# A 1 MB weight load issued eight heads earlier, and nine more dummy products in a fused attention and expert kernel

## What was changed

The load of `Ws_up` (1 MB, to `sup_raw`) is issued ahead of the copies of head 6 in place of head 14. `FILLS` has nine more entries at slots that exist (there are 94): two at 1, two at 31, two at 32, one at 33, one at 66, one at 67. The entries above 93, which were never used, are dropped, and the list is sorted.

```diff
 WARM = 20
-FILLS = (18, 4, 3, 0, 19, 6, 4, 15, 17, 3, 7, 13, 55, 60, 71, 189, 126, 238, 219, 257, 161, 243)
+FILLS = (0, 1, 1, 3, 3, 4, 4, 6, 7, 13, 15, 17, 18, 19, 31, 31, 32, 32, 33, 55, 60, 66, 67, 71)
 ROWS_AT = (4, 7)
 SMALL_LD = 8
-SUP_LD = 14
+SUP_LD = 6
 EXP_LD = 16
```

## The program it belongs to

```
x = x + tanh(g_xattn) * xattn(layernorm(x), ctx, ctx)
x = x + tanh(g_ffn)   * moe(layernorm(x))

xattn: 8 heads per batch entry; a head is 32 of the 256 sequence rows of q, k and v
  qk  = einsum('bdm,bdn->bmn', qh, kh) / sqrt(32)      # 512 x 512 per head
  ret = einsum('bmn,bcn->bcm', softmax(qk), vh)
moe: 6 routed experts (512 -> 256 gated by silu -> 512), top 6 of 8 router
  columns, and one shared block silu(x @ Ws_up + bs_up) @ Ws_down + bs_down
```

## The kernel as it stood

| | before |
|---|---|
| time, median of 3 runs | 230.49 us |
| profiled execution: time, span of its slowest core (core 0) | 230.32 us, 227.6 us |
| spans of the eight cores | 222.7 to 227.6 us |
| TensorE busy, core 0 | 210.9 us (93%) |
| VectorE, ScalarE, GpSimd busy, core 0 | 122.3, 110.4, 141.3 us |
| dummy products into the denominators' bank (weight loads), core 0 | 13 |
| all waits of TensorE's scores for copies (DMA), cores 0 to 7 | 3.7, 1.3, 0.5, 3.4, none, 3.1, 0.3, 1.3 us |
| granted clock from 70 to 74 us, cores 0, 2, 5, 6 | 0.63, 1.00, 0.59, 1.00 |
| granted clock from 10 to 14 us, core 6 | 0.62 |

### One profiled run, no edit

How to read it: one execution, slowest core, us unless ns; L and a number is a source line. 1 busy time by engine, 2 the same in 40 slices (tenths; PEclk the granted TensorE clock), 3 DMA queues, 4 the chain that set the end, 5 groups by cost and what they waited for, 6 DMA issues and landing times. The chain is left out here.

```text
span 227.6 us, 3136 instructions; the slowest of 8 cores (222.7 to 227.6 us)
## 1 busy us (share of the span) xinstructions
PE 210.9 (93%) x1054; PEld 142.6 (63%) x1056; DVE 122.3 (54%) x217; ACT 110.4 (48%) x192; POOL 141.3 (62%) x134
## 2 busy tenths in 40 slices
PE   7978998799995989899998999999999999999994
PEld 2444633335431532586786888888888888888882
DVE  3688858687992754962783485134134224214404
ACT  4999983778662896235542443233333333333100
POOL 5488966782894887534649298665765765665120
PEclk9999999999997999999999999999999999999999
DMA  5454352443367602999990000000000000000004
GB/s 120 124 174 104 93 142 47 102 104 84 92 189 196 217 0 60 280 275 307 283 355 15 0 3 0 0 0 0 3 0 0 0 0 3 0 0 0 0 0 184
DMA packets 15574, 20.24 MB, mean 89 GB/s; under 512 B 2684, under 2 KB 8856, under 8 KB 15560
## 3 DMA queue, kind: packets, MB, share of 16 engines
q1 hardware_dynamic: 15560, 20.06, 30.7%
HBM read 13.68 MB, written 1.05 MB: 65 GB/s over the span
## 5 line engine op out<-in xcount | busy, mean ns | idle before, releaser
L698 DVE TENSOR_REDUCE negmax<-ps_s 128x1 fp32r<-128x512 f32 x64 | 41.4, 678 | 13.6 <-PE ps_s L873 13.2
L514 POOL TENSOR_TENSOR arena<-probs,arena 128x512 fp32r<-128x512 f32 x30 | 39.3, 1312 | 15.2 <-ACT arena L626 15.2
L626 ACT ACTIVATE arena<-probs 128x512 fp32r<-128x512 f32 x30 | 18.9, 632 | 54.4 <-PE ps_t L813 19.8
L600 ACT ACTIVATE probs<-ps_t 128x512 f32<-128x512 f32 x64 | 36.1, 594 | 14.0 <-PE ps_t L894 13.3
L519 POOL TENSOR_TENSOR arena<-hv,arena 128x512 fp32r<-128x512 f32 x16 | 21.0, 1314 | 25.7 <-DVE arena L798 25.7
L873 PE MATMUL ps_s<-arena 96*128 96x512 f32 x64 | 30.4, 478 | 6.3 <-DMA arena<-arena 3.7
L894 PE MATMUL ps_t<-arena 97*128 97x512 f32 x64 | 27.5, 432 | 3.0 <-ACT arena L592 1.6
L873 PEld LDWEIGHTS ps_s<-arena 96*128 96x128 f32 x64 | 12.1, 190 | 22.8 <-DVE negmax L698 9.7
L492 POOL TENSOR_TENSOR sdn_raw<-probs 128x512 f32<-128x512 f32 x16 | 20.4, 1278 | 8.5 <-PE ps_d L919 4.8
L811 PE MATMUL ps_t<-xt,arena 128*128 128x512 f32 (+1 forms) x64 | 23.4, 365 | 0.5 <-ACT hv L645 0.5
L811 PE MATMUL ps_s<-xt,arena 128*128 128x512 f32 (+1 forms) x64 | 23.5, 367 | 0.1
(11 more groups left out here) (159 smaller groups left out, 398.3 us busy)
## 6 DMA issues: line engine op xcount, KB each, us to landing
arena<-arena SPq DMA_DIRECT2D x81, 64.0 KB, 2.0
probs<-in_L_ffn_Wgate SPq DMA_DIRECT2D x5, 512.0 KB, 10.5
probs<-in_L_ffn_Wup SPq DMA_DIRECT2D x5, 512.0 KB, 11.1
probs<-in_L_ffn_Wdown SPq DMA_DIRECT2D x5, 512.0 KB, 10.5
xa<-in_x SPq DMA_DIRECT2D x4, 256.0 KB, 3.0
ct<-in_ctx SPq DMA_DIRECT2D x4, 256.0 KB, 3.8
sup_raw<-in_L_ffn_Ws_up SPq DMA_DIRECT2D x1, 1024.0 KB, 8.3
sdn_raw<-in_L_ffn_Ws_down SPq DMA_DIRECT2D x1, 1024.0 KB, 12.5
```

Source lines behind the costliest of these rows:

```text
L514: gp.tensor_tensor(shaped(w_slot(u)[:, 1, :], src), src, shaped(w_slot(u)[:, 0, :], src).bitcast(F32), ALU.subtract).then_inc(wlo_rdy, 1)
L600: nc.scalar.activation(probs[:, g % 2, h % HG, c, :], ps_t[c % 2][:], ACT.Exp).then_inc(t_free, 1)
L626: nc.scalar.activation(shaped(w_slot(u)[:, 0, :], src), src, ACT.Copy).then_inc(whi_rdy, 1)
L698: v.tensor_reduce(negmax[:, h % 2, c:c + 1], ps_s[c % 2][:], axis=AX.X, op=ALU.max, negate=True)\
```

## A guess before measuring

TensorE was taken to bound the kernel where the change acts. Core 0: 227.6 - 2.75 - 0.9 + 1.0 = about 225.0 us; slowest core between that and 226.9, plus 2.7: likeliest 228.6 us, range 226.8 to 230.6.

## Timing with the edit

Change in run time: -0.64%.

The changed kernel takes 229.66 us (median of 20 executions, 227.55 to 230.56) against 230.95 us for the kernel before beside it (20 executions). The ratio is 0.9936, 95% interval 0.9908 to 0.9964: 0.6% faster.

What follows compares the result with a forecast made beforehand.

Steps and rivals of the forecast that it cites:

- the wait for operand copies at head 14 goes with the load: Ahead of the fifteenth head's first score on core 0: moving the 1 MB load removes a 2.75 us wait.
- 0.9 us of low clock after it: Stretch after that wait on core 0, at a granted clock of 0.63: perhaps 0.9 us more gained.
- heads 6 and 8 give back 1.0 us: Head 6 waits some 0.7 us for copies, head 8's queue issues 0.6 us later: together priced at 1.0 us lost.
- way to slower: Waits at heads 6 and 8 grow to 2 us or more, clock falls, on a late core: about 231.5 us; slower 0.23.
- the slowest core ends between 225.0 and 226.9 us: End of the span: core 0 falls to about 225.0 us, core 6 at 226.9 us gains little and may end last.
- the two dummy products cost about nothing: First head, slot 1: the two issued products fall into a wait for the row maximum, costing about nothing.
- the time stands 2.7 us above the span: Outside the cores' spans: 2.7 us is added to the slowest core's span to give the time.
- seven of nine entries issue nothing: Slots 31 to 33, 66 and 67: neither branch is taken, so only the two at slot 1 are issued.

## Review

### Why the prediction was right in direction and near in time, with two wrong steps that partly cancelled

The gain has two parts. In a second measurement on one chip the change took the mean time from 230.04 to 228.83 us. Of these 1.21 us, 0.57 us (standard error 0.07) lie outside the cores' spans and come from TensorE's program being two products longer, which the runs show. The other 0.64 us (standard error 0.29) are the slowest core's span; they are put down to the moved load, and the size of this part is not well known. The forecast was 228.6 us (226.8 to 230.6); the kernel took 229.66 us against 230.95 beside it, ratio 0.9936 (0.9908 to 0.9964).

- **That the wait for operand copies at head 14 goes with the load: right.** The forecast took away 2.75 us of waiting for copies at head 14, behind a 1 MB load, and 0.9 us of low clock after it, on core 0. In the profile after no core waits there, and head 9 to head 14, which took 22.00 to 24.85 us by core, takes 22.01 to 22.09 us on all. With the load's move alone it took 21.99 to 22.04 us. The stretch behind head 14 took 23.58 us on core 0 before and 22.61 us after. At its new place the load holds up head 6's copies: they were through at 26.6 to 27.8 us before and at 29.5 to 33.3 us after. That copies wait behind an earlier load of their queue agrees with the Trainium skill, DMA: Bandwidth & Descriptors, section Two DMAs through the same engine are not ordered: within one queue of one engine descriptors start in order.
- **That heads 6 and 8 give back 1.0 us: right in kind, and in the mean about in size, but not on the slowest core.** Head 4 to head 9 takes 24.20 us in the mean of the cores before and 25.78 us after, 1.58 us more. In two other profiles with the load at head 6 it takes 24.86 and 25.13 us. With the load behind all copies head 4 to head 6 took 9.44 to 9.48 us on every core, against up to 11.72 us with it at head 6. On the slowest core after, head 4 to head 9 took 28.10 us: ScalarE stood 4.29 us for the small loads issued behind, TensorE 1.51 us for ScalarE and 1.09 us for head 8's copies, and the granted clock was 0.57 from 44 to 50 us. Slow issues on that core made the small loads late, and no run shows that the load caused them. The forecast had as its way to slower a wait of 2 us or more at heads 6 and 8 with a falling clock. The waits there came to 2 us or more on two cores (2.18 and 2.25 us) and the low clock on six, and this cost less than the change brought.
- **That the slowest core ends between 225.0 and 226.9 us: missed.** It ended at 227.8 us in the profile, at 227.61 us in the mean of the first measurement and at 227.05 us in that of the second. The mean of all eight spans does not fall (224.96 before, 225.14 after): the load's cost is spread over more cores and, as far as the numbers reach, made smaller at its worst. The fastest core shows the other side, 222.52 us before and 223.20 after. With the load at head 6 the mean slowest span of three kernels was 0.35, 0.64 and 1.08 us below that of the kernel before on the same chip (standard errors 0.3 to 0.4); with the load left at head 14 that of two kernels was 0.23 and 0.01 us below. The smallest of the three, 0.35 us, is the load's move alone and by itself not clear of noise.
- **That the two dummy products cost about nothing, and that the time stands 2.7 us above the span: the step that failed.** It was right that seven of nine entries issue nothing (15 weight loads against 13). But the two that are issued are worth 0.6 us, and not where they stand. Two dummy products behind TensorE's last one, with nothing else changed, brought the time above the slowest span from 2.35 to 1.81 us. Two of the 20 dummy products ahead of the first head taken out of the changed kernel put it back from 1.78 to 2.50 us. The longer programs load code 9 times within the span on every core, those of the old length 8 times (one core in one of them 9).

The trace shows what became of the ninth load in the programs of the old length: on 16 of 24 cores it starts 1.66 to 2.21 us behind the end of the span, on one it starts ahead of that end, on seven it is not on record. In the longer programs it starts 8.3 to 9.0 us ahead of the end on all 40 cores. In the three profiles of the old length the slowest core has this late load; it was through 2.95 to 3.14 us behind the span's end, and the time ended 2.7 to 2.9 us behind it. In the five of the longer programs the time ended 1.73 to 1.82 us behind. So the two products pull a load of code from behind the work to ahead of its end. That the time waits for this load is the plain reading of these numbers; no record shows what ends the time.

The forecast's 228.6 us was a slowest span of 225.9 us and 2.7 us above it. Measured were 227.05 to 227.61 us and 1.8 us: a span 1.2 to 1.7 us too low was partly made up by a distance 0.9 us too high, and that is luck. The two products at the first head may also help the clock there: a low clock from about 11 to 14 us stands on 4 of 24 cores without them and on none of 40 with them. But on those four head 4 begins at 21.64 to 21.80 us, against 21.60 us in the mean of the kernel before, and the slowest span with the products alone, 227.42 us against 227.65 before (standard errors 0.27 and 0.18), shows no gain clear of noise.

### What to carry to other kernels

Subtract the slowest span from the time, execution by execution, before explaining a difference of half a per cent: a change in the length of an engine's program can move the part that no span holds, and a dummy at the end of the program, where nothing waits, tells this apart from an effect of its place. In this kernel a 1 MB load in a queue that also carries small copies cost whichever copies came next, and moving it moved the wait; to gain the whole wait, one would look for a place where the next copies have more slack than the load takes to land (6.2 to 9.4 us in the profile after). Where eight cores decide by the slowest, look at the spread of a wait over the cores and not at its mean: here the mean of the spans stayed (224.96 and 225.14 us), while the longest fell by 0.64 us, with a standard error of 0.29.

### What was not expected of the hardware

The time above the slowest span was not a constant. With programs of the old length it ran from 1.73 to 2.96 us between executions of one kernel; with two matrix products more (and one code load more within the span) it was 1.74 to 1.95 us in four kernels, one of them measured twice. In the programs of the old length that load mostly came behind the span's end. The Trainium skill, Runtime: NRT & Kernel Launch, section Instruction fetch mechanics, tells that a taken branch to code outside the loaded blocks forces a load before execution can go on. That would fit a load behind the end of the work; no run here shows such a branch.
